# Keys, values and the values-by-output-weights product made between band units instead of ahead of them

### Which function is being tuned?

```python
hq = (q @ Wq).reshape(Bq, Lq, D_K, N_HEADS)
hk = (k @ Wk).reshape(Bq, Lk, D_K, N_HEADS)
hv = (v @ Wv).reshape(Bq, Lk, D_V, N_HEADS)
attn = jnp.einsum('bidn,bjdn->bijn', hq, hk)
b_full = jnp.einsum('bidn,jdn->bijn', hq, head_r)
attn = attn + jnp.take_along_axis(b_full, idx[None, :, :, None], axis=2)
...
attn = jax.nn.softmax(attn, axis=2)
out = jnp.einsum('bijn,bjdn->bidn', attn, hv)
hw = jax.nn.sigmoid(q @ head_w)
out = out * hw[:, :, None, :]
out = out.reshape(Bq, Lq, D_V * N_HEADS) @ Wo + residual
```

### Which lines change?

The first stage keeps only the position table and the queries of the first four tiles. The values (`hv`), the product (`vo`), the keys (`hk`), the folded keys (`ka`) and the other queries (`qn`) become steps of the common list, two evacuations each (one on ScalarE, one on VectorE; `qn` has one, on ScalarE) in banks 4 and 5. `vo` is made for chunks of 128, 128 and 52 of the 308 context rows instead of 77 rows of each batch, so that there are 48 products instead of 64, and 12 evacuations instead of 16; its store to the scratch is six transfers (a step `vw`) instead of one. The loads are issued in another order, and the subtraction from the query weights on GpSimd comes earlier. The list of steps is a new one from end to end; its beginning before and after:

The diff, cut to its core:

```diff
+VCH = -(-BJ // P)
+VROWS = [min(P, BJ - P * c) for c in range(VCH)]
+VO_PARTS = [(b, c, max(J * b, P * c), min(J * b + J, P * c + P)) for b in range(B) for c in range(VCH)
+            if max(J * b, P * c) < min(J * b + J, P * c + P)]
...
-        vo = view(RW[0:J, :], D)
+        vo = view(RW[:, 0:VCH * NH * D], NH * D).rearrange("p c (n m) -> p c n m", m=D)
...
-        parts = {"c": (0, 1, 2), "pt": (0, 1), "pu": (2,)}
+        parts = {"c": (0, 1, 2), "pt": (0, 1), "pu": (2,), "hv": (0, 1), "vo": (0, 1), "hk": (0, 1), "ka": (0, 1), "qn": (0,), "qw": (0,)}
...
+        two = numbered("hv", "vo", "hk", "ka")
+        all_of = lambda kind: max(k for (name, n), k in two.items() if name == kind) + 1
+        turn_bank = lambda kind, n, i: 4 + turn[(kind, n), i] % 2
...
+        def evacuate(copy, kind, n, i):
+
+            bank = ps[:, turn_bank(kind, n, i), :]
+            j = 2 * n + i
+            if kind == "hv":
+                return copy(hvT[:, j, :], bank[:, 0:BJ])
+            if kind == "hk":
+                return copy(hkT[:, j, :], bank[:, 0:BJ])
+            if kind == "vo":
+                c, k = divmod(j, 4)
+                rows = slice(0, VROWS[c])
+                return copy(vo[rows, c, same_half(k), :], view(bank[rows, :], D))
+            return copy(keys[:, :, j, :], view(bank[:, 0:BJ], J))
...
                 load(wr, "wr", in_r)
+                load_x(0)
+                load(wq, "wq", in_wq)
+                load(wk, "wk", in_wk)
+                load_x(1)
+                load(wqT, "wqT", in_a)
+                load_x(2)
+                load_x(3)
                 load(wv, "wv", in_wv)
-                for g in range(GROUPS):
-                    sp.dma_start(x[:, tiles(g), :], d["x"][:, tiles(g), :]).then_inc(in_x[g], 16)
-                load(wk, "wk", in_wk)
-                load(wqT, "wqT", in_a)
-                load(wq, "wq", in_wq)
                 load(wraw, "wffn", in_ffn)
 
...
+                        for kind, first in (("ka", 0), ("hv", 3), ("vo", 4)):
+                            if t >= first:
+                                sp.wait_ge(two_done, 2 * all_of(kind))
                     for h in range(P // ROWS):
                         src = skew[t][ROWS * h:ROWS * h + ROWS]
                         rows = bass.AP(src.tensor, src.offset + ROWS - 1, [[NH * WIN - 1, ROWS], [WIN, NH], [1, J]])
...
+                def first_rstd(g):
+                    pool.wait_ge(ln0_done, g + 1)
+                    link(nc.gpsimd.tensor_scalar(ve[:, tiles(g)], mv[:, tiles(g), 1], EPS, None, ALU.add))
+                    nc.gpsimd.tensor_tensor(rstd0[:, tiles(g)], ve[:, tiles(g)], mhalf[:, :], ALU.pow).then_inc(ln0_rstd, 1)
+
+                def qs_step(g):
+                    first_rstd(g)
+
+                def wt_step(_):
 
                     pool.wait_ge(in_a, 16)
                     pool.wait_ge(in_small, 16 * 3)
                     link(nc.gpsimd.tensor_copy(a0, wqT[:, :, 0]))
                     link(nc.gpsimd.tensor_tensor(wqT[:, :, 1:D], wqT[:, :, 1:D], a0.unsqueeze(2).to_broadcast([P, PAIRS, D - 1]), ALU.subtract))
                     nc.gpsimd.tensor_copy(wqT[:, :, 0], ubt.to_broadcast([P, PAIRS])).then_inc(wqT_ready, 1)
-                    pool.wait_ge(in_wq, 16 * 2)
-                    nc.gpsimd.tensor_tensor(wq, wq, wq0, ALU.subtract).then_inc(wq_ready, 1)
                     both = [a.unsqueeze(1).to_broadcast([P, B, NH]) for a in (hw_in, hw0)]
                     nc.gpsimd.tensor_tensor(keysG[:, :, NJ:NJG], both[0], both[1], ALU.subtract).then_inc(hw_ready, 1)
 
...
                     act.dma_start(bbc[:, :], d["ln_b"].partition_broadcast(P)).then_inc(in_const, 16)
                     act.dma_start(mask8[0:J, :], d["maskT"]).then_inc(in_mask, 16)
                     act.dma_start(mov[:, :].bitcast(U16), d["maskdiag"]).then_inc(in_mask, 16)
-                    for j in range(0, JOBS, 2):
+                    for j in range(0, JOB_Q, 2):
                         act.wait_ge(pe_job, j + 1)
-                        evacuate(nc.scalar.copy, j).then_inc(act_job, 1)
-                        if j == JOB_HK:
-
-                            act.wait_ge(act_job, evens(JOB_HK))
-                            act.wait_ge(dve_job, odds(JOB_HK))
-                            act.dma_start(scratch.rearrange("b n j m -> j (b n) m"), vo).then_inc(vo_out, 16)
+                        table_half(nc.scalar.copy, j).then_inc(act_job, 1)
+                    act.wait_ge(qt_done, 1)
+                    nc.scalar.copy(qT[:, tiles(0), :], bank4(0)).then_inc(q_out, 1)
+
+                def first_of_two(kind):
+                    def step(n):
+                        act.wait_ge(two_done, 2 * two[kind, n] + 1)
+                        evacuate(nc.scalar.copy, kind, n, 0).then_inc(two_act, 1)
+                    return step
+
+                def vw_step(_):
+
+                    act.wait_ge(two_act, all_of("vo"))
+                    act.wait_ge(two_dve, all_of("vo"))
+                    for b, c, lo, hi in VO_PARTS:
+                        act.dma_start(scratch[b, :, lo - J * b:hi - J * b, :].rearrange("n j m -> j n m"), vo[lo - P * c:hi - P * c, c, :, :]).then_inc(vo_out, 16)
+
+                def qn_step(g):
+                    act.wait_ge(qt_done, g + 1)
+                    nc.scalar.copy(qT[:, tiles(g), :], bank4(turn_bank("qn", g, 0))).then_inc(q_out, 1)
 
...
+                def first_tokens(g):
+
+                    dve.wait_ge(ln0_rstd, g + 1)
+                    if g >= 2:
+                        dve.wait_ge(qt_done, g - 1)
+                    for t in range(GT * g, GT * g + GT):
+                        last = nc.vector.tensor_scalar(qtok[:, t % 8, 1:D], x[:, t, 1:D], mean_of(t), rstd0[:, t:t + 1], ALU.subtract, ALU.mult)
+                    last.then_inc(q_done, 1)
...
-                    jobs(JOB_R, JOB_VO)
-                    for g in range(GROUPS):
-                        dve.wait_ge(in_x[g], 16)
-                        statistics(g, ln0_done)
+                    jobs(0, 4)
+                    dve.wait_ge(in_x[0], 16)
+                    statistics(0, ln0_done)
+                    jobs(4, 10)
+                    first_tokens(0)
+                    jobs(10, JOB_Q)
+
+                def qs_step(g):
+                    dve.wait_ge(in_x[g], 16)
+                    statistics(g, ln0_done)
+
+                def qn_step(g):
+                    first_tokens(g)
+                    if g == GROUPS - 1:
+                        nc.vector.scalar_tensor_tensor(nmr[:, :], mv[:, :, 0], -1.0, rstd0[:, :], ALU.mult, ALU.mult)
+
+                def second_of_two(kind):
+                    def step(n):
+                        dve.wait_ge(two_done, 2 * two[kind, n] + 2)
+                        evacuate(nc.vector.tensor_copy, kind, n, 1).then_inc(two_dve, 1)
+                    return step
+
+                def ws_step(_):
+
                     dve.wait_ge(in_ffn, 16)
-
                     nc.vector.tensor_reduce(out=wsum[:, 0:3], in_=wraw, axis=AX.X, op=ALU.add,
                                             apply_absolute_value=True).then_inc(wpart_done, 1)
-                    jobs(JOB_VO, JOB_HK)
...
                     dve.wait_ge(wsum_done, 1)
-                    link(nc.vector.tensor_scalar(wmean[:, 0:3], ps[:, SUM_BANK, 0:3], 1.0 / (INNER * D), 1e-5, ALU.mult, ALU.max))
+                    nc.vector.tensor_scalar(wmean[:, 0:3], ps[:, turn_bank("qw", 0, 0), 0:3], 1.0 / (INNER * D), 1e-5, ALU.mult, ALU.max).then_inc(mean_done, 1)
+                    dve.wait_ge(mean_done, 1)
+                    dve.wait_ge(qt_done, GROUPS)
+                    dve.wait_ge(two_done, 2 * all_of("vo"))
...
+                def transpose_queries(g, bank):
+                    pe.wait_ge(q_done, g + 1)
+                    for k in range(GT):
+                        last = nc.tensor.transpose(ps[:, bank, P * k:P * k + P], qtok[:, (GT * g + k) % 8, :], ident[:, :])
+                    last.then_inc(qt_done, 1)
+
+                def qn_step(g):
+                    turn_free(turn[("qn", g), 0])
+                    transpose_queries(g, turn_bank("qn", g, 0))
+
+                def project_context(kind, w, loaded):
+                    def step(n):
+                        pe.wait_ge(in_ctx, 16)
                         pe.wait_ge(loaded, 16)
-                        for g in range(PAIRS):
-                            bank_free(base + g)
-                            nc.tensor.matmul(ps[:, (base + g) % 8, 0:BJ], w[:, P * g:P * g + P], ctxT, start=True, stop=True).then_inc(pe_job, 1)
-                        if base == JOB_HK:
-                            break
-                        pe.wait_ge(in_wo, 16)
-                        pe.wait_ge(act_job, evens(JOB_VO))
-                        pe.wait_ge(dve_job, odds(JOB_VO))
-                        for k in range(16):
-                            bank_free(JOB_VO + k)
-                            b = k // 4
```

(152 more changed lines are left out.)

24 lines of the change are left out of this document (14 added, 10 removed).

### What does the profiler show before the change?

How to read it: one execution, slowest core, us unless ns; L and a number is a source line. 1 busy time by engine, 2 the same in 40 slices (tenths; PEclk the granted TensorE clock), 3 DMA queues, 4 the chain that set the end, 5 groups by cost and what they waited for, 6 DMA issues and landing times.

```text
span 383.3 us, 10450 instructions
## 1 busy us (share of the span) xinstructions
PE 359.5 (94%) x4042; PEld 269.5 (70%) x4042; DVE 249.1 (65%) x742; ACT 245.2 (64%) x511; POOL 139.2 (36%) x138
## 2 busy tenths in 40 slices
PE   8989798999999999999985898999999999999996
PEld 8687454554556755479544877879888888898795
DVE  1597611556787388899999686856786665364353
ACT  1434466644774576857885897788788777655421
POOL 0081000011675369654887865432711120131000
PEclk9989999999999999999999699999999999999999
DMA  8904445998988667799714000000000000000000
GB/s 273 387 24 118 147 165 188 231 229 238 292 204 176 136 147 161 191 181 198 139 15 205 0 3 0 2 2 0 3 28 2 2 1 0 29 3 0 30 0 29
DMA packets 58228, 40.06 MB, mean 105 GB/s; under 512 B 36692, under 2 KB 55516, under 8 KB 57923
## 3 DMA queue, kind: packets, MB, share of 16 engines
q1 hardware_dynamic: 51480, 34.79, 36.5%
q10 hardware_dynamic: 6699, 4.60, 3.8%
HBM read 21.65 MB, written 17.73 MB: 103 GB/s over the span
## 4 chain that ended last, share of the span: by engine, by line
PE 80%; DVE 11%; ACT 3%; issue 3%; DMA 2%; DVEq 0%; SPq 0%; POOL 0%; ACTq 0%; POOLq 0%
PE ps L1170 15%; PE ps L984 8%; PE ps L1010 8%; PE ps L1048 7%; PE ps L963 4%; PE ps L1153 4%; PE ps L968 4%; PE ps L1032 4%; PE ps L1155 4%; PE ps L1154 3%; PE ps L923 2%; PE ps L916 2%; PE ps L1012 2%; DMA RP<-in_ew 2%; PE ps L1067 2%
## 5 line engine op out<-in xcount | busy, mean ns | idle before, releaser
L1170 PEld LDWEIGHTS ps<-RE,RP 128*128 128x128 f32 x512 | 60.4, 192 | 3.7 <-issue 1.9
L1170 PE MATMUL ps<-RE,RP 128*128 128x128 f32 x512 | 62.1, 276 | 0.2 <-DVE x L889 0.2
L432 POOL TENSOR_TENSOR RS<-RS,mx 128x1232 f32<-128x1232 f32 x16 | 36.0, 2250 | 72.1 <-DVE mx L768 72.1
L668 ACT ACTIVATE RP<-ps,RL 128x512 f32<-128x512 f32 x64 | 43.8, 687 | 28.2 <-PE ps L1155 27.6
L889 DVE SCALAR_TENSOR_TENSOR x<-ps,RL,x 128x128 f32<-128x128 f32 x128 | 36.0, 344 | 31.1 <-PE ps L1170 30.3
L1010 PE MATMUL ps<-keysA,qT 128*128 128x512 f32 (+1 forms) x96 | 43.2, 532 | 1.9 <-DVE RS L762 1.8
L984 PEld LDWEIGHTS ps<-RP 64*32 64x32 f32 x2048 | 25.8, 105 | 26.2 <-issue 21.8
L436 POOL TENSOR_TENSOR RS<-RS,fac 128x1232 f32<-128x1232 f32 x16 | 36.0, 2250 | 20.0 <-DVE fac L778 19.3
L984 PE MATMUL ps<-RP 64*32 64x108 f32 x2048 | 37.4, 258 | 3.3 <-DVE RP L754 2.5
L1048 PEld LDWEIGHTS ps<-outV,RT 128*128 128x128 f32 (+1 forms) x320 | 37.3, 192 | 3.4 <-issue 2.8
L1048 PE MATMUL ps<-outV,RT 128*128 128x128 f32 (+1 forms) x320 | 38.7, 276 | 0.7 <-DVE y L786 0.6
(11 more groups left out here) (152 smaller groups left out, 694.3 us busy)
## 6 DMA issues: line engine op xcount, KB each, us to landing
skew_scratch<-RP SPq DMA_DIRECT2D x64, 216.0 KB, 3.8
RS<-skew_scratch SPq DMA_DIRECT2D x64, 154.0 KB, 4.3
vo_scratch<-RW ACTq DMA_DIRECT2D x1, 2464.0 KB
outV<-vo_scratch SPq DMA_DIRECT2D x4, 576.0 KB, 5.5
x<-in_x SPq DMA_DIRECT2D x4, 256.0 KB, 8.3
RE<-in_ew SPq DMA_DIRECT2D x1, 1024.0 KB, 4.8
RP<-in_ew SPq DMA_DIRECT2D x1, 1024.0 KB, 6.8
out<-x SPq DMA_DIRECT2D x4, 256.0 KB, 2.1
```

The lines of the kernel that those rows point to most:

```text
L432: nc.gpsimd.tensor_tensor(s_heads(t), s_heads(t), wide(mx, t), ALU.subtract).then_inc(sm_sub, 1)
L668: nc.scalar.activation(ehT[:, k, :], ps[:, e1_bank(g, k), :], ACT.Silu, bias=eb1[:, k:k + 1]).then_inc(eh_done, 1)
L1170: last = nc.tensor.matmul(ps[:, e2_bank(g, e), D * k:D * k + D], ehT[:, 2 * e + i, P * k:P * k + P], ew2[:, 2 * e + i, :], start=(i == 0), ...
```

### How long did it take before?

| | |
|---|---|
| median of three runs | 385.46 us |
| the profiled execution's own time | 385.06 us |
| its span in the profile | 383.3 us |
| TensorE matmul busy (PE) | 359.5 us, 94% |
| VectorE busy (DVE) | 249.1 us, 65% |
| ScalarE busy (ACT) | 245.2 us, 64% |
| GpSimd busy (POOL) | 139.2 us, 36% |
| chain that ended last | PE 80%, DVE 11%, ACT 3%, issue 3%, DMA 2% |

### What was expected?

TensorE was taken to bound the kernel where the change acts. Work removed and idle time filled summed to 8.2 us, less about 1 us, a gain of 7 us: 378 us predicted, range 370 to 386 us.

### Faster or slower?

The kernel now needs 1.1% more time.

The changed kernel takes 388.77 us, the median of ten executions, against 385.47 us for ten of the kernel before beside it: a ratio of 1.011, with a 95% interval of 1.0084 to 1.0136. It is slower by 1.1%, 3.3 us by the medians. The profiled execution took 388.48 us, with a span of 386.2 us.

A forecast was written before the change was run, and what follows sets the result against it.

The forecast's parts named there:

- now falls among the band transfers, but its reader comes late: Store of the product, moved between the band units: its late reader was set against the move; no cost was counted.
- The strongest way to the other side: 200 to 260 us: softmax or feed-forward starved, 7.8 us more idle, clock some 3 us; about 389 us; slower: chance 0.12.
- Waits of the first stage: First stage: TensorE's waits of 2.4 us for evacuations around the product and 1.3 for queries shrink; 2.5 us counted.
- The clock from 20 to 30 us: First stage: granted clock 0.83 against 1.00 in neighbours; without the gap up to 1.7 us gained, 1.5 counted.
- Waits for VectorE's band copies: Band stage: TensorE waits 2.5 us for these copies; steps put between should hide about 1.5 us.
- The quarter of the products: Values times output weights: 48 products instead of 64 remove a quarter of 10.8 us busy, 2.7 us.
- The lone transpose group and the weight reduction ahead of the first band copy: Ahead of the first head queries and first band copy: these now stand in the way; about 1 us taken off.

### Why was the prediction wrong?

The prediction was 378 us (370 to 386), with 0.75 on faster; the measured time is 388.77 us, slower by 1.1%.

**The main cause.** The product of values and output weights is written to device memory by six transfers instead of one, and ScalarE issues them one behind the other in the middle of the band units (the position scores; before a unit TensorE waits until ScalarE or VectorE has copied out an earlier one). An issue was held while earlier transfers of its queue drained, up to 7.95 us for one, so ScalarE made no band copy from 77 to 92 us; TensorE waited 10.3 us in one piece and then ran some 5 us of new work at half clock. With the same six transfers issued by SyncE the kernel took 374.47 us, 14 us less, with the same bytes, the same order of steps and the same slow transfer. With the one transfer of the kernel before cut in four, and nothing else changed, that kernel went from 384.54 to 392.18 us.

**The step that failed** was the sentence that the store "now falls among the band transfers, but its reader comes late". That put the store at nothing, and it cost about 14 us. The store was judged by the engine that waits for its data, and by what it may collide with, and not by the engine that issues it. The diff showed six issues in ScalarE's list between two band units, and ScalarE makes the band copies for which TensorE waits. That the one issue had been cheap before (0.32 us) said nothing of the second and third.

**The strongest way to the other side** was placed wrongly. The prediction saw it in the softmax or feed-forward stretch at 200 to 260 us, whose idle time would double. TensorE is without a matmul there for 8.6 us after the change (60 less 51.4 busy) and was for 7.8 before, and the clock is 0.97 instead of 0.94. The loss came from another place, so that the 389 us named for this case lie so near the measured 388.77 is chance.

**The gain was right in direction and somewhat too small.** The sum was 8.2 us before a deduction of 1; with the stores taken off ScalarE the kernel is 10.4 us faster than before by the ratio (0.9729 of 385.12 us; 9.1 to 11.8 us over its interval). In the traces of these two kernels TensorE's busy time fell by 3.7 us (359.5 to 355.9), where the products and the clock were counted at 4.2, and its idle time by about 7 us (23.8 to 16.7), where waits were counted at 4.0. So the term set too small is the waits. Term by term, read in the changed kernel where no other is named:

- Waits of the first stage, for the copies around the product and for the queries: 3.7 us before, of which 2.5 were counted; 0.6 us are left, so 3.1 came.
- The clock from 20 to 30 us: 0.83 before, 1.00 after, which fits the 1.5 us counted for it. The prediction placed all of the waits above in that stretch; in the trace before only one of 1.6 us stands there (24.0 to 25.6 us), and the others at 18 and between 41 and 44 us, at a clock of 1.00.
- Waits for VectorE's band copies: 2.5 us before, 1.5 counted as gain; 0.5 us are left, so 2.0 came (with the stores issued by SyncE none are left).
- Waits for VectorE's additions in the content scores, which the prediction did not name: 1.8 us before, 0.5 after.
- The quarter of the products: 2.7 us were counted, but the busy time fell only from 10.8 to 10.0 us. The 96 records of 281 ns would be 27 us one behind the other, so they overlap, and busy time need not fall with their number. A bound from the other side: with 64 products and one transfer from ScalarE the kernel took 378.4 us, 3.9 us more than with 48 products and six transfers from SyncE. That difference also holds four evacuations and the change of issuer, which were not tried apart.
- The lone transpose group and the weight reduction ahead of the first band copy: 1 us was deducted; TensorE's waits there are 0.8 us and the 0.5 us named above for the band copies.

These terms do not add up to the whole 10.4 us gained; how the rest divides stays open.

**Why six transfers held so long.** Part of it is the number of rows: the 51-row transfer moved 66 GB/s at a DMA share of 0.22, and cut in 48 and 3 rows it left a hold of 11.1 us instead of 15.1 and a time of 384.16 us. The rest is that back-to-back issues wait for transfers ahead of them: four transfers of 77 rows from the same place held ScalarE for 8.8 us and cost 7.4 us against one. How far a transfer must have drained before the next issue ends was not tried apart.

### What carries over to other kernels?

A transfer's issue is work of the engine that issues it: look at the issuer's next duty, and at what is still draining ahead of it in the same queue, before a transfer is cut in pieces or moved into a loop. Give bulk stores to an engine that nobody waits for within their time, or keep them in one piece (one issue of 0.32 us here). Spacing them helps in part: with 2.4 to 8.5 us between them five of the six issues took 0.3 us, and the one behind the 51-row store 3.85 us. Choose row counts by the DMA share that they reach (51 rows 0.22, 77 rows 0.77).

### What did the runs show of the hardware that was not expected?

The time that an issue takes on its engine is not fixed: 0.32 us for a lone store or the first of a series, up to 7.95 us behind a slow store. The Trainium skill, "DMA: Bandwidth & Descriptors", section "Issuing engines are not separate DMA queues", says that the sequencer time to initiate a transfer is usually small relative to the transfer itself. Here six initiations back to back took 15 us, and choosing another issuer was worth 14 us; for such a series the measurement decides.

A pause of TensorE cost more than its length. With the six stores still issued by ScalarE but spread over the band units, one wait of 2.7 us was followed by a clock of 0.50 from about 74 to 84 us, in which TensorE was busy for 8.9 us; half of that, 4.5 us, is an estimate of what the clock cost. By the ratios to the kernel before (0.9914 and 0.9729) that kernel is some 7 us slower than the one whose stores SyncE issues, close to 2.7 and 4.5 together. The latter had no such pause, and its clock stayed at 1.00 up to 200 us.
